# Edge logits of a graph network: the small projection held stationary, the attributes moving

### What is the reference?

```python
for _ in range(3):
    cur = segment_sum(edge_val[:, None] * cur[src], dst)
    acc = acc + cur
x = layernorm(x + acc)

h = (x @ W_node.T).reshape(N, 4, 32)
e = (edge_attr_64 @ W_edge.T).reshape(E, 4, 32)
att = sum(concatenate([h[src], h[tgt], e], axis=-1) * a, axis=-1)   # E x 4
att = where(att > 0, att, 0.2 * att)
# softmax over the edges of a target, weighted sum of h[src], second layernorm
```

### What does the change do?

`wedge` becomes the stationary side. For four chunks at a time, four products run with `tile_position=(0, 32 * j)`: each writes 32 rows of bank 7 and moves up to 512 columns of one chunk of `eaT`. `wedge` has four forms (`r`), each 32 columns wide with eight columns filled, so that four rounds of four chunks add up in the one bank, each in rows of its own. After 16 chunks ScalarE copies bank 7 to the new tile `elT`, TensorE turns it with four transposes into bank 4, and ScalarE spreads bank 4 over `elog` with several strided copies. `eaT` grows from four to eight buffers, a chunk is always a run of whole pairs of tiles across the group, and the logits take NE + 4 slots in place of NE + 2. The flag test moves from bank 4 to bank 2, and the product of the weights from bank 2 to bank 1.

```diff
@@ -45,13 +45,16 @@
 AHEAD = 3
 FREE = NB - 4
 RING = 6
-UNITS = [(k, u, min(2, SH - u)) for k in range(2) for u in range(0, SH, 2)]
-CHUNKS = [UNITS[i:i + BPB] for i in range(0, len(UNITS), BPB)]
-NC = len(CHUNKS)
+PAIRS = SG // 2
+NC = -(-PAIRS // BPB)
 NE = NG * NC
 EPRE = 3 * NC
 EPB = 4
-ER = 4
+ER = 8
+NM = NE // 4
+QM = 4
+NQ = -(-NM // QM)
+NS = NE + 4
 DR = 5
 RR = 3
 LB = 4
@@ -93,7 +106,7 @@
         far = sb("far", [P, 4, H, NB], BF16)
         lane_h, lane_i = sb("lane_h", [P, 1], F32), sb("lane_i", [P, 2], I32)
         acat, wn, we2 = sb("acat", [P, 3, H], F32), sb("wn", [P, D], F32), sb("we2", [P, 2, DE], F32)
-        wext, wedge = sb("wext", [P, GW], F32), sb("wedge", [P, 2 * H], F32)
+        wext, wedge = sb("wext", [P, GW], F32), sb("wedge", [P, QM, 4 * 2 * H], F32)
         st = sb("st", [P, 4, NB], F32)
         junk = sb("junk", [P, D], F32)
         bad, flag = sb("bad", [P, 3], F32), sb("flag", [P, 1], I32)
@@ -111,6 +124,7 @@
         with ExitStack() as early:
             ea = sb("ea", [P, 2, 2, SH, DE], F32, early)
             eaT = sb("eaT", [P, ER, BANK], F32, early)
+            elT = sb("elT", [P, BANK], F32, early)
             with ExitStack() as c:
 
                 dst_h = sb("dst_h", [P, RW + U], I32, c)
@@ -595,20 +609,37 @@
                         pe.wait_ge(s[f"ea{g % 2}"], (g // 2 + 1) * 32 + (16 if g == NG - 1 else 0))
                     if q >= 2:
                         pe.wait_ge(s["eaT_sb"], q - 1)
-                    for n, (k, u, w) in enumerate(CHUNKS[ci]):
-                        m = pe.transpose(bank[5 + q % 2][0:w * DE, n * P:(n + 1) * P],
-                                         ea[:, g % 2, k, u:u + w, :].rearrange("p u d -> p (u d)"), ident[:, :])
+                    tiles = ea[:, g % 2, :, :, :].rearrange("p k u d -> p (k u d)")
+                    for n in range(chunk_width(q) // P):
+                        t = ci * BPB + n
+                        m = pe.transpose(bank[5 + q % 2][:, n * P:(n + 1) * P], tiles[:, t * P:(t + 1) * P], ident[:, :])
                     m.then_inc(s["eaT_ps"], 1)
-                q -= 2
-                if 0 <= q:
-                    g, ci = divmod(q, NC)
-                    if ci == 0 and g:
-                        pe.wait_ge(s["elog_sb"], g)
-                    pe.wait_ge(s["eaT_sb"], q + 1)
-                    for n, (k, u, w) in enumerate(CHUNKS[ci]):
-                        m = pe.matmul(bank[7][:, (k * SH + u) * H:(k * SH + u + w) * H],
-                                      eaT[0:w * DE, q % ER, n * P:(n + 1) * P], wedge[0:w * DE, 0:w * H], start=True, stop=True)
-                    m.then_inc(s["eaT_used"], 1)
+                if q >= 5 and q % 4 == 1:
+                    products((q - 5) // 4)
+                if q >= 19 and q % 16 == 3:
+                    logits_back((q - 19) // 16)
+                if q == NS - 1:
+                    logits_back(NQ - 1)
+
+            def products(m):
+
+                e, r = divmod(m, QM)
+                if r == 0 and e:
+                    pe.wait_ge(s["elT_sb"], e)
+                pe.wait_ge(s["eaT_sb"], 4 * m + 4)
+                for j in range(4):
+                    w = chunk_width(4 * m + j)
+                    mm = pe.matmul(bank[7][32 * j:32 * j + 32, 0:w], wedge[:, r, :], eaT[:, (4 * m + j) % ER, 0:w],
+                                   start=(r == 0), stop=(m + 1 == last_product(e)), tile_position=(0, 32 * j))
+                mm.then_inc(s["eaT_used"], 1)
+
+            def logits_back(e):
+                pe.wait_ge(s["elT_sb"], e + 1)
+                if e:
+                    pe.wait_ge(s["elog_sb"], e)
+                for n in range(BPB):
+                    m = pe.transpose(bank[4][:, n * P:(n + 1) * P], elT[:, n * P:(n + 1) * P], ident[:, :])
+                m.then_inc(s["elT_ps"], 1)
 
             for q in range(EPRE):
                 logits(q)
@@ -651,11 +682,11 @@
                     for hf in range(2):
                         n = 2 * j + hf
                         octet(n, 0)
-                        if q < NE + 2:
+                        if q < NS:
                             logits(q)
                             q += 1
                         octet(n, 1)
-                        if q < NE + 2:
+                        if q < NS:
                             logits(q)
                             q += 1
                         octet(n, 2)
@@ -832,7 +863,7 @@
                     m.then_inc(s["g_tot"], 1)
 
             def any_path():
-                for q in range(EPRE, NE + 2):
+                for q in range(EPRE, NS):
                     logits(q)
                 for k in range(LAYERS):
                     any_tiles(k)
@@ -864,10 +895,11 @@
             act.wait_ge(s["wt_ps"], 1)
             act.copy(wext[:, 0:D], bank[0][:, 0:D])
             act.copy(wext[:, D:GW], bank[1][:, 0:2 * H])
-            act.mul(wedge[:, :], ones[:, 0:2 * H], 0.0)
+            act.mul(wedge[:, :, :].rearrange("p r n -> p (r n)"), ones[:, :], 0.0)
             act.drain()
-            act.copy(wedge[0:DE, 0:H], bank[2][0:DE, 0:H])
-            act.copy(wedge[DE:2 * DE, H:2 * H], bank[2][DE:2 * DE, 0:H])
+            for r in range(QM):
+                act.copy(wedge[0:DE, r, r * 2 * H:r * 2 * H + H], bank[1][0:DE, 2 * H:3 * H])
+                act.copy(wedge[DE:2 * DE, r, r * 2 * H + H:(r + 1) * 2 * H], bank[1][DE:2 * DE, 2 * H:3 * H])
             act.drain()
             act.nop().then_inc(s["wt_sb"], 1)
             act.wait_ge(s["ld_w"], 48)
@@ -881,20 +913,36 @@
 
             def logits(q):
                 if q < NE:
-                    units = CHUNKS[q % NC]
                     act.wait_ge(s["eaT_ps"], q + 1)
                     if q >= ER:
-                        act.wait_ge(s["eaT_used"], q - ER + 1)
-                    full = sum(w == 2 for _, _, w in units) * P
-                    m = act.copy(eaT[:, q % ER, 0:full], bank[5 + q % 2][:, 0:full])
-                    if full < len(units) * P:
-                        m = act.copy(eaT[0:DE, q % ER, full:full + P], bank[5 + q % 2][0:DE, full:full + P])
-                    m.then_inc(s["eaT_sb"], 1)
-                g, ci = divmod(q - 2, NC)
-                if q >= 2 and ci == NC - 1:
-                    act.wait_ge(s["eaT_used"], (g + 1) * NC)
-                    act.copy(elog[:, g * SG:(g + 1) * SG, :], bank[7][:, 0:SG * H].rearrange("p (t f) -> p t f", f=H))\
-                        .then_inc(s["elog_sb"], 1)
+                        act.wait_ge(s["eaT_used"], (q - ER) // 4 + 1)
+                    w = chunk_width(q)
+                    act.copy(eaT[:, q % ER, 0:w], bank[5 + q % 2][:, 0:w]).then_inc(s["eaT_sb"], 1)
+                if q >= 18 and q % 16 == 2:
+                    logits_out((q - 18) // 16)
+                if q >= 20 and q % 16 == 4:
+                    logits_in((q - 20) // 16)
+                if q == NS - 1:
+                    logits_out(NQ - 1)
+                    logits_in(NQ - 1)
+
+            def logits_out(e):
+                act.wait_ge(s["eaT_used"], last_product(e))
+                if e:
+                    act.wait_ge(s["elT_ps"], e)
+                act.copy(elT[:, :], bank[7][:, :]).then_inc(s["elT_sb"], 1)
+
+            def logits_in(e):
+
+                act.wait_ge(s["elT_ps"], e + 1)
+                back = bank[4][:, :].rearrange("p (n j r f) -> p j n r f", n=BPB, j=4, r=QM)
+                for r in range(last_product(e) - QM * e):
+                    t0 = (2 * e + r // 2) * SG + r % 2 * (SG + 2) // 2
+                    whole = 4 - r % 2
+                    m = act.copy(elog[:, t0:t0 + 8 * whole, :].rearrange("p (j n u) h -> p j n (u h)", j=whole, n=BPB), back[:, 0:whole, :, r, :])
+                    if whole < 4:
+                        m = act.copy(elog[:, t0 + 24:t0 + 30, :].rearrange("p (n u) h -> p n (u h)", n=BPB - 1), back[:, whole, 0:BPB - 1, r, :])
+                m.then_inc(s["elog_sb"], 1)
 
             for q in range(EPRE):
                 logits(q)
```

More of the change, by code:

```diff
@@ L67, with chunk_width, last_product @@
 assert NE - EPRE == EPB * 20 and NPC * PC == NB
+assert NC == 8 and NE % 4 == 0 and QM * 4 == 2 * NC
+def chunk_width(q):
+    return min(BPB, PAIRS - q % NC * BPB) * P
+def last_product(e):
+    return min(NM, QM * (e + 1))
 def build(nc, x, src, dst, edge_attr, edge_weight, w_node, w_edge, att, out):
@@ L190, in build @@
             wp1 wp2 wp3 wr1 wr2 ints rec_out rowi_ready dr0 dr1 dr2 dr3 dr4 dr_used off_ready wt_ps wt_sb
-            eaT_ps eaT_sb eaT_used elog_sb
+            eaT_ps eaT_sb eaT_used elT_sb elT_ps elog_sb
             recs0 recs1 recs2 z_dve z_act clean j_ps dup_sb dup0 dup1 dup2 lh_ready oct_ps oct_sb adj0 adj1
@@ L307, in adjacency @@
                     if j == FREE:
-                        sp.wait_ge(s["elog_sb"], NG)
+                        sp.wait_ge(s["elog_sb"], NQ)
                         sp.wait_ge(s["eaT_ps"], NE)
@@ L543, in any_path @@
             def any_path():
```

(10 more changed lines are left out.)

### What does the profiler show before the change?

The page is one execution under the profiler, slowest core; times in us unless marked ns, Lnnn a source line. Parts: engine busy times, 40 slices in busy tenths (PEclk is TensorE's granted clock), DMA queues, the critical chain, the costliest instruction groups (busy, mean ns, idle before and its releaser), DMA issues.

```text
span 1526.7 us, 49859 instructions
## 1 busy us (share of the span) xinstructions
PE 1339.4 (88%) x22570; PEld 980.0 (64%) x22570; DVE 970.0 (64%) x1417; ACT 636.7 (42%) x1150; POOL 205.8 (13%) x177
## 2 busy tenths in 40 slices
PE   3969999997699999999999798864988888888896
PEld 3968999996544454445445788863666666666664
DVE  5479999999410010000111788879999999989993
ACT  3226665665200000001112000005887777888786
POOL 2521112110000000000000000014332222221000
PEclk9999999999899999999999799995999999999998
DMA  6627888866889879959893476730000000000000
GB/s 218 223 86 198 248 227 247 237 186 168 241 294 383 291 264 354 303 179 392 302 354 127 116 221 195 210 94 17 17 14 14 14 16 14 14 14 10 17 14 25
DMA packets 214639, 250.30 MB, mean 164 GB/s; under 512 B 43578, under 2 KB 146487, under 8 KB 214294
## 3 DMA queue, kind: packets, MB, share of 16 engines
q1 hardware_dynamic: 210422, 236.52, 47.8%
q0 software_dynamic: 4000, 10.54, 2.3%
HBM read 197.88 MB, written 49.14 MB: 162 GB/s over the span
## 4 chain that ended last, share of the span: by engine, by line
PE 53%; DVE 19%; DVEq 12%; DMA 8%; issue 3%; SPq 3%; ACT 2%; POOL 0%; ACTq 0%; POOLq 0%
PE banks L714 25%; PE banks L641 8%; DVE Lq L1373 6%; DVEq L1355 5%; PE banks L609 4%; PE banks L783 4%; PE banks L794 3%; DVEq L1334 3%; PE banks L599 3%; PE banks L751 3%; DMA drow<-in_dst,rowi 2%; DMA lob<-slp 2%; DMA hib<-slp 2%; DVE sel L1321 2%; SPq L305 1%
## 5 line engine op out<-in xcount | busy, mean ns | idle before, releaser
L1043 ACT COPY Att<-banks 128x800 f32<-128x800 f32 x400 | 319.2, 831 | 98.7 <-PE banks L783 97.4
L783 PE MATMUL banks<-Hx,Lq 64*128 64x100 f16 x6400 | 220.3, 213 | 66.6 <-DVE Hx L1382 64.0
L783 PEld LDWEIGHTS banks<-Hx,Lq 64*128 64x128 f16 x6400 | 163.6, 98 | 140.8 <-DVE Hx L1382 74.4
L794 PE MATMUL banks<-Att,xa 128*32 128x128 f32 x5000 | 214.8, 288 | 0.0
L1382 DVE TENSOR_TENSOR Hx<-Hq,wdup 128x3328 f16<-128x3328 f16 x100 | 194.2, 1984 | 3.7
L641 PE MATMUL banks<-L,Hw 128*52 128x128 bf16 x4800 | 169.7, 226 | 30.1 <-DVE Hw L1208 17.0
L641 PEld LDWEIGHTS banks<-L,Hw 128*52 128x52 bf16 x4800 | 146.1, 109 | 39.8 <-DVE Hw L1208 18.2
L925 ACT COPY rows<-banks 116x512 f32<-116x512 f32 x200 | 117.3, 588 | 128.6 <-PE banks L641 82.5
L751 PE MATMUL banks<-Tp,lob 128*128 128x100 bf16 x2418 | 149.8, 208 | 16.5 <-DVE sel L1321 13.8
L751 PEld LDWEIGHTS banks<-Tp,lob 128*128 128x128 bf16 x2418 | 145.0, 98 | 20.4 <-DVE sel L1321 11.5
L1208 DVE TENSOR_TENSOR Hw<-Hh,dupw 64x2496 bf16<-64x2496 bf16 x100 | 145.3, 1453 | 11.8 <-PE banks L641 8.9
(11 more groups left out here) (174 smaller groups left out, 1356.8 us busy)
## 6 DMA issues: line engine op xcount, KB each, us to landing
pieces<-adj SPq DMA_DIRECT2D x90, 1280.0 KB, 8.4
adj<-rows SPq DMA_DIRECT2D x100, 416.0 KB
lob<-slp SPq DMA_DIRECT2D x26, 992.0 KB, 6.3
ea<-in_edge_attr SPq DMA_DIRECT2D x25, 992.0 KB, 9.0
hib<-slp SPq DMA_DIRECT2D x78, 64.0 KB, 4.8
pieces<-adj SPq DMA_DIRECT2D x15, 320.0 KB, 3.1
lh_d<-dup SPq DMA_DIRECT2D x25, 64.0 KB, 4.6
lhd<-lh_d SPq DMA_DIRECT2D x25, 64.0 KB, 1.8
```

Of the source, the lines that this page charges most:

```text
L783: m = pe.matmul(bank[i % 3 * 2 + d][:, v * H * NB:(v + 1) * H * NB].rearrange("p (h i) -> p h i", h=H), Lq[n % 2][rows, pp, :], Hx[n % 2][ ...
L794: m = pe.matmul(bank[7][h * HD:(h + 1) * HD, 0:P], xa[:, i, h * HD:(h + 1) * HD], Att[j % 2][:, h * NB + i, :], start=(i == 0), stop=(i == ...
L1043: m = act.copy(o, banks[:, i2:i2 + 2, 0:4 * H * NB].rearrange("p d (q i) -> p d i q", q=4))
```

### How fast was the old version?

| | |
|---|---|
| time, median of three runs | 1530.3 us |
| span of the profiled execution | 1526.7 us |
| PE busy (TensorE matmul) | 1339.4 us, 88% |
| PEld busy (weight load) | 980.0 us, 64% |
| DVE busy (VectorE) | 970.0 us, 64% |
| ACT busy (ScalarE) | 636.7 us, 42% |
| mean granted TensorE clock (share of full speed) | 0.962 |
| chain that ended last | PE 53%, DVE 19%, DVEq 12%, DMA 8% |

### Did it help?

Slower: a run takes 1.6% more time than it did.

The changed kernel took 1553.78 us (median of 4 runs, 1548.7 to 1560.6) against 1529.47 us before (median of 4). The ratio is 1.0161, 95% interval 1.0135 to 1.0187: slower by 1.6%, about 24 us, and outside the predicted range.

A forecast was written before the change was run, and what follows sets the result against it. The prediction took VectorE, at 12.14 us a block against about 12.25, to bound the adjacency stage. Its sum was 1530.3 - 3.2 (gain) + 1.1 (`wedge` copies and clear), about 1528.2 us, range 1521 to 1535.

The forecast's parts named there:

- The step that failed: Adjacency stage: after VectorE the chain goes through the row stores, taken as unchanged; no term in the sum.
- The floor of VectorE: Adjacency stage: it still ends when VectorE is through, at 12.14 us a block (two `L` builds).
- The gain of the relief: Adjacency stage: lighter TensorE gains at most about 2 us over 20 blocks, perhaps 2 at the start; sum took 3.2.
- The cost in the prologue: Ahead of the `rec` copy: eight small ScalarE copies in place of two and a wider clear cost about 1.1 us.
- The TensorE work removed: Small products in the adjacency stage: about 0.9 us a slot falls to 0.3 us a chunk, some 50 us gone.
- The strongest way to slower: Adjacency stage: idle TensorE's clock falls, octets stall VectorE through two `Hw` buffers, about 1536 us; slower overall had chance 0.10.

The follow-up runs named there:

- the old kernel with the new starts: Kernel before plus 480 unused bytes behind `wedge` and 32 directly ahead of `rows`, so only `rows` start at a multiple of 256: 1529.16 us, ratio 0.9992.
- the shift by 128: Kernel before with an unused tile of 128 bytes per partition behind `wedge`: 1548.8 us, ratio 1.0101.

### Why was the prediction wrong?

**The main cause.** The change made the kernel slower by 24 us because it moved the source of the row stores in SBUF, not because of what it does with the logits. `wedge` grew by 480 bytes per partition, and the tiles `rows`, which had started at a multiple of 256 bytes, now started 224 bytes past one. The 512-byte packets of the stores then took 35.9 ns on average in place of 30.1, and the stores set the pace of the adjacency stage. Moving the two tiles `rows` by 32 unused bytes, with nothing else changed, brought the changed kernel from 1553.8 to 1516.0 and 1519.0 us on two chips. Moving the old kernel by 480 unused bytes, with no instruction changed, took it from about 1530 to 1568.7 us, and putting only `rows` back brought 1529.2 us. The unchanged kernel itself took 1529.5, 1533.1 and 1531.6 us in the three sets of runs, so the chips differ by far less than these steps.

**The step that failed.** The prediction said that after VectorE the chain goes through the row stores, "which don't change", and its sum ended at 1528.2 us. The code of the stores did not change; their source address did. The sum had no term for that, and by the differences between the medians the term is 33 to 40 us. The diff held it in plain sight: a tile declared ahead of nearly all others grows from 32 to 512 bytes, and everything behind it shifts by an amount that is no multiple of 256.

**Why a few ns a packet cost so much.** The stage stores 100 times 416 KB, which is 83200 packets of 512 bytes. An estimate from these rows: 5.8 ns more for each, spread over 16 DMA engines, is 30 us of the 33 to 40, and the 2.8 ns more at remainder 128 are 15 us, where that shift cost 15.7 us by the medians. The stage had little room for it, which the prediction did not weigh: from 182 to 280 us the DMA share was 0.82 beside VectorE's 95.11 of 98 us, and ScalarE already waited 41.9 us for stores to land. The tiles `rows` have two buffers, so a store that lands later holds up the copies of the block after next. Through ScalarE it then holds up TensorE, whose wait for ScalarE rose from 9.4 to 68.7 us, and at last VectorE, whose wait for TensorE rose from 8.9 to 27.5 us.

**The floor of VectorE: right.** The forecast was that the stage cannot go faster than VectorE's 12.14 us a block. In one profile, with `rows` at a multiple of 256, the changed kernel's `L` builds start at 90.21 us for the first block and 345.26 us for the 22nd, that is 255.05 us for 21 blocks, 12.145 us each.

**The gain of the relief: right in kind, too small.** The prediction bounded what a lighter TensorE brings at about 2 us in the steady part of the stage and perhaps 2 us at its start, and its sum took 3.2 us, which is neither of these nor their 4. With the tiles at equal starts on one chip the whole change brought 12.6 us between the spans, 10.2 of them by the time the layers start. The start of the stage was mis-sized. Before, the first six blocks, 90.86 to 169.27 us, take 78.41 us, and 77.3 us in the old kernel with the new starts. All three profiles of the changed kernel with `rows` at a multiple of 256 take 72.8 to 72.9 us, VectorE's floor. That is about 4.4 and 5.5 us less, and not 2. In the 15 blocks behind them no gain is certain: the old kernel takes 184.0 and 187.8 us in its two profiles, the changed one 187.9, 187.5 and 182.2 us, and the last of these is the floor. In the two longer ones ScalarE still waits 56.6 and 53.2 us for stores over the stage, against 45.0 us in the shortest. The layers start at 426.0 and 427.7 us with the old kernel and at 421.9, 422.8 and 417.5 us with the changed one, so over all pairs the stage wins 3.2 to 10.2 us. The 8.9 us that VectorE had waited for TensorE, which the prediction had read from the trace, lie in this range. Of the one pair's 12.6 us, the other 2.4 came in later stages. There the stage of the scores was 3.7 us shorter, for which no cause was shown. Nor was it shown how much of the gain is due to the doubled buffers of `eaT` and how much to the lighter products.

**The cost in the prologue: seen, but not found in the result.** The prediction charged 1.1 us for the eight small copies with which ScalarE fills `wedge`. ScalarE's `rec` copy behind them does start 0.84 us later (16.81 for 15.97 us). The first `L` build starts at 91.32 us against 90.86. Over the eight profiles it starts between 90.20 and 91.52 us, on average at 90.6 us with the old code and 91.0 us with the new. The gathers between the two points scatter by more than the cost.

**The TensorE work removed: more than estimated.** The prediction put the small products at 0.9 us a chunk before and 0.3 us after, and the work removed at some 50 us, which fits 80 chunks at 0.6 us. Its own rows give 122.0 us for 104 chunks, 1.17 us each, and after the change 44.5 us are left, 0.43 us each. So 77.5 us went over all chunks. It did not matter, as TensorE was no longer what ended the stage.

**The strongest way to slower: its condition came true, its effect did not.** The prediction feared that an idle TensorE is granted a lower clock and that this stalls VectorE, for about 1536 us. The granted clock did fall once TensorE idled, to 0.89 of full speed from 97 to 182 us in the changed kernel, and TensorE spent 19 of these 85 us at the 1.2 GHz level. But with `rows` at a multiple of 256 the clock was 0.91 to 0.93 in the same window, and the first six blocks kept their 12.14 us. So the fall of the clock was not the cause.

### What carries over to other kernels?

When a diff changes the size of any tile, list the SBUF start of every tile behind it that a DMA reads or writes in small packets, and compare the remainders of 256 before and after. When a stage slows down with its DMA share unchanged and its GB/s lower, divide the share by the packets: a longer packet at equal size is a reason to look at the addresses before the order of the work. Two runs settle it, the old kernel with an unused tile of the added size, and the new kernel with an unused tile that restores the start. Here the second turned a loss of 1.6% into a gain of 0.7 to 1.0%.

### What did the hardware show that was not expected?

- A store of 512-byte packets from SBUF to DRAM depends on the start of its source. With the source at a multiple of 256 bytes the mean was 30.1 to 30.4 ns a packet, at remainder 128 it was 32.9 ns, and at remainder 224 it was 35.9 and 36.1 ns. For the whole kernel before that was 1529.2 us, 1548.8 us and 1568.7 us. The Trainium skill, page "DMA: Bandwidth & Descriptors", section "How a descriptor splits into AXI transactions", says that the first transaction of a descriptor which does not start at a multiple of 256 bytes begins at the boundary below it, and that the unused bytes still cost beats. Worked out by that rule, an estimate, a 512-byte packet has 16 beats of 32 bytes at remainder 0, 20 at 128 and 23 at 224. The order agrees with the measured means, and so does the slower third of the packets (those of 30 to 59 ns), whose median went from 33 to 39 to 46 ns. That two thirds of the packets stayed at 27 ns whatever the start is not explained by it, and no run here shows why.
- The loads of 2048 bytes hardly showed it. Pieces of 2048 bytes into a tile at remainder 224 had a median of 85 ns a packet (mean 90.7 to 91.4), and 84 ns at remainder 0 (mean 88.6 and 89.7). With `ea`, `eaT` and `pieces` moved to remainder 0 as well the changed kernel took 1521.2 us, against 1519.0 us with `rows` alone.
- The loads of 256 bytes did show it. By the sizes of the tiles ahead of it, `hib`, which is loaded in packets of 256 bytes for the stage of the scores, starts at remainder 32 in the kernel before, at 160 with the shift by 128, and at 0 in the changed kernel. The 25792 packets from 760 us on took 20.5 ns on average in the kernel before, and 21.0 ns in the changed kernel with everything moved by 32 bytes, which puts `hib` at 32 too. At remainder 160 they took 19.5 ns, and in the five kernels with `hib` at 0 18.1 to 18.3 ns. No time of a kernel here shows an effect of it: of the two kernels that differ by 3.7 us in the stage of the scores, both have `hib` at 0.
